# Moving a causal mask from TensorE to GpSimd selects, a norm's end to VectorE, and reordering the steps of a three-layer attention kernel

## What was changed

In S units the matmul that adds the large negative number to `attend` goes, with its table `future_t`. Instead GpSimd sets the future entries of `probs` to zero after the exponential (`zero_future`, a select by position), and `values` waits for it quad by quad. The softmax's sum is formed by `values`, so it sees the zeros. The end of the attention's norm, multiply by rstd and add the offset, becomes one VectorE instruction (`finish`) in place of two on GpSimd. The step lists of all five engines are written anew. On TensorE `transpose_o` moves into the next step, behind `first_scores`; scores and attends alternate; the tail's matmuls stand before the projections and right after `values`. The diff, cut (declarations and setup of removed tables, and wait lines of the same kind, left out):

```diff
             def attend(u, q):
                 last = nc.tensor.matmul(dst[:, :], packed[:, s, 1, q, :], spread[:, s, 0, :, q, :],
-                                        start=True, stop=l != SELF)
-                if l == SELF:
-                    last = nc.tensor.matmul(dst[:, :], ident_b[:, :],
-                                            future_t[:, :].unsqueeze(1).broadcast_to([128, BLOCKS, S]),
-                                            start=False, stop=True)
+                                        start=True, stop=True)
             def values(u):
                 for q in range(QUADS):
                     pe.wait_ge(exp_done.sem, exp_done(u, q + 1))
+                    pe.wait_ge(causal.sem, causal(u, q + 1))
 # TensorE
             def step(u):
+                transpose_o(u - 1)
+                select(u + 2, 0)
+                select(u + 2, 1)
+                score(u + 1, 0)
+                attend(u, 0)
+                score(u + 1, 1)
+                attend(u, 1)
+                tail(u - 1, 0)
+                score(u + 1, 2)
+                front_transpose(u + 3)
+                attend(u, 2)
+                score(u + 1, 3)
                 attend(u, 3)
-                score(u + 1, 3)
+                tail(u - 1, 1)
                 project_qk(u + 3)
                 values(u)
+                transpose_negmax(u + 1)
+                tail(u - 1, 2)
                 project_v(u + 3)
-                transpose_negmax(u + 1)
-                tail(u - 1, 1)
-                transpose_o(u)
                 first_scores(u + 3)
-                select(u + 3, 0)
-                select(u + 3, 1)
-                tail(u - 1, 2)
-                score(u + 2, 0)
-                attend(u + 1, 0)
-                attend(u + 1, 1)
-                score(u + 2, 1)
-                score(u + 2, 2)
-                tail(u, 0)
-                attend(u + 1, 2)
-                front_transpose(u + 4)
 # ScalarE
             def step(u):
+                pack(u + 2, 0)
+                mask_ctx(u + 3)
+                pack(u + 2, 1)
+                exponentials(u, 0)
+                tail_evac(u - 1, 0)
+                exponentials(u, 1)
+                evacuate_x_T(u + 3)
+                exponentials(u, 2)
                 exponentials(u, 3)
+                tail_evac(u - 1, 1)
                 high_parts(u + 3)
                 evacuate_o(u)
                 evacuate_negmax(u + 1)
                 evacuate_v(u + 3)
-                tail_evac(u - 1, 1)
-                mask_ctx(u + 4)
-                pack(u + 3, 0)
-                pack(u + 3, 1)
-                exponentials(u + 1, 0)
-                exponentials(u + 1, 1)
-                tail_evac(u, 0)
-                evacuate_x_T(u + 4)
-                exponentials(u + 1, 2)
 # VectorE
+            def finish(u):
+                if not exists(u) or layer_of(u) == OUTER:
+                    return
+                m = seq_of(u)
+                dve.wait_ge(norm.sem, norm(u))
+                dve.wait_ge(rstd_ready.sem, rstd_ready(u))
+                dst, beta, done = (x1, LN1B, x1_ready) if layer_of(u) == SELF else (x2, LN2B, x2_ready)
+                nc.vector.scalar_tensor_tensor(dst[:, m, :], scaled[:, :], rstd[:, 0:1], rows_sb[:, beta, :], ALU.mult,
+                                               ALU.add).then_inc(done.sem, 1)
             def step(u):
+                length_mask(u + 2, 3)
+                attention_out(u - 1, 5)
+                maxima(u + 1, 0)
+                finish(u - 1)
+                maxima(u + 1, 1)
+                prepare(u, SELF, 0)
+                maxima(u + 1, 2)
+                prepare(u + 4, CROSS, 0)
+                maxima(u + 1, 3)
                 split_maxima(u + 1, 0)
                 split_maxima(u + 1, 1)
                 low_parts(u + 3)
-                prepare(u + 2, SELF, 0)
-                prepare(u + 4, CROSS, 0)
                 prepare(u + 4, CROSS, 1)
+                tail_out(u - 2, 4)
+                prepare(u, SELF, 1)
+                tail_out(u - 1, 1)
+                tail_out(u - 1, 2)
+                length_mask(u + 3, 0)
                 attention_out(u, 0)
+                length_mask(u + 3, 1)
                 attention_out(u, 1)
-                length_mask(u + 3, 0)
+                tail_out(u - 1, 3)
                 attention_out(u, 2)
-                length_mask(u + 3, 1)
                 attention_out(u, 3)
-                prepare(u + 2, SELF, 1)
                 length_mask(u + 3, 2)
                 attention_out(u, 4)
-                length_mask(u + 3, 3)
-                attention_out(u, 5)
-                tail_out(u - 1, 1)
-                maxima(u + 2, 0)
-                tail_out(u - 1, 2)
-                maxima(u + 2, 1)
-                tail_out(u - 1, 3)
-                maxima(u + 2, 2)
-                maxima(u + 2, 3)
-                tail_out(u - 1, 4)
 # GpSimd
             def attention_rstd(u):
                 nc.gpsimd.tensor_tensor(rstd[:, :], var_eps[:, :], minus_half[:, :],
                                         ALU.pow).then_inc(rstd_ready.sem, 1)
-                pool.wait_ge(rstd_ready.sem, rstd_ready(u))
-                pool.wait_ge(norm.sem, norm(u))
-                nc.gpsimd.tensor_scalar(normed[:, :], scaled[:, :], rstd[:, 0:1], None,
-                                        ALU.mult).then_inc(normed_ready.sem, 1)
-                pool.wait_ge(normed_ready.sem, normed_ready(u))
-                ...
-                    nc.gpsimd.tensor_tensor(x2[:, m, :], normed[:, :], rows_sb[:, LN2B, :],
-                                            ALU.add).then_inc(x2_ready.sem, 1)
+            def zero_future(u, q):
+                if not exists(u) or layer_of(u) != SELF:
+                    return
+                pool.wait_ge(exp_done.sem, exp_done(u, q + 1))
+                view = probs[:, q, :].rearrange("p (j s) -> p j s", j=BLOCKS)
+                nc.gpsimd.affine_select(out=view, in_=view, compare_op=ALU.is_ge, fill=0.0, base=0,
+                                        pattern=[[0, BLOCKS], [1, S]], channel_multiplier=-1).then_inc(causal.sem, 1)
             def step(u):
                 tail_rstd(u - 3)
                 attention_rstd(u - 1)
+                cross_inputs(u - 1)
+                zero_future(u, 0)
+                zero_future(u, 1)
                 outer_inputs(u - 1)
-                cross_inputs(u - 1)
+                zero_future(u, 2)
+                zero_future(u, 3)
                 spread_first(u + 3)
 # SP
             def step(u):
-                store(u - 3)
                 put_length(u + 2, 0)
                 put_spread(u + 2)
                 put_length(u + 2, 1)
                 put_negmax(u + 1)
+                store(u - 2)
```

More of the change, by code:

```diff
@@ L168, in xattn_kernel @@
         future_s = sb("future_s", [128, 128], BF16)
-        future_t = sb("future_t", [128, 128], BF16)
         iota_t = sb("iota_t", [H, S])
@@ L212, in xattn_kernel @@
         scaled = sb("scaled", [128, D])
-        normed = sb("normed", [128, D])
         ctx_v = sb("ctx_v", [128, D])
@@ L301, in xattn_kernel @@
         rstd2_ready = event("rstd2_ready", {CROSS: 1, OUTER: 1})
-        normed_ready = event("normed_ready", {SELF: 1, CROSS: 1})
         normed2_ready = event("normed2_ready", {CROSS: 1, OUTER: 1})
+        causal = event("causal", {SELF: QUADS})
         first_ready = event("first_ready", {SELF: 1, CROSS: 1})
@@ L320, in tail_raises @@
             return tail_norm(w, 1)
-        N_POOL_SETUP = 7
+        N_POOL_SETUP = 6
         @block.tensor
@@ L765, in attention_out @@
                     dve.wait_ge(norm.sem, norm(u, 5))
-                    dve.wait_ge(normed_ready.sem, normed_ready(u - 1))
+                    dve.wait_ge(x1_ready.sem, x1_ready(u - 1))
+                    dve.wait_ge(x2_ready.sem, x2_ready(u - 1))
                     centre(scaled, y, mean_var, LN1G if l == SELF else LN2G, norm)
+            def finish(u):
[7 more added lines that the diff above has]
+                                               ALU.add).then_inc(done.sem, 1)
             def tail_out(w, part):
@@ L841, in attention_rstd @@
                 pool.wait_ge(eps_ready.sem, eps_ready(u))
+                pool.wait_ge(x1_ready.sem, x1_ready(u - 1))
+                pool.wait_ge(x2_ready.sem, x2_ready(u - 1))
                 nc.gpsimd.tensor_tensor(rstd[:, :], var_eps[:, :], minus_half[:, :],
                                         ALU.pow).then_inc(rstd_ready.sem, 1)
-                pool.wait_ge(rstd_ready.sem, rstd_ready(u))
-                pool.wait_ge(norm.sem, norm(u))
-                nc.gpsimd.tensor_scalar(normed[:, :], scaled[:, :], rstd[:, 0:1], None,
-                                        ALU.mult).then_inc(normed_ready.sem, 1)
-                pool.wait_ge(normed_ready.sem, normed_ready(u))
-                m = seq_of(u)
-                if layer_of(u) == SELF:
```

(9 more changed lines are left out.)

## The computation

```
def _mha(x, kv, Wq, Wk, Wv, mask, causal):
    energy = jnp.einsum('bhsk,bhtk->bhst', Q, K)
    lengths = jnp.sum(energy[:, :, 0, :] != 0, axis=-1)
    energy = jnp.where(cols[None, None, None, :] >= lengths[:, :, None, None], -jnp.inf, energy)
    if causal:
        energy = jnp.where(cols[None, :] > cols[:, None], -jnp.inf, energy)
    score = jax.nn.softmax(energy / jnp.sqrt(dk), axis=-1)
    out = jnp.einsum('bhst,bhtk->bhsk', score, V) * m
...
z = _mha(x, x, Wq1, Wk1, Wv1, mask0, causal=True)
x1 = _layernorm(x + z, ln1_g, ln1_b)
z = _mha(x1, context, Wq2, Wk2, Wv2, mask1, causal=False)
x2 = _layernorm(x1 + z, ln2_g, ln2_b)
z = jnp.maximum(x2 @ fc1_w.T + fc1_b, 0.0) * mask0
z = (z @ fc2_w.T + fc2_b) * mask0
x3 = _layernorm(x2 + z, ln3_g, ln3_b)
# third layer: attention of x3 to the context, then
x = context @ W_o.T + b_o + x3
return _layernorm(x, ln_gamma, ln_beta)
```

## The kernel as it stood

| | |
|---|---|
| median of 3 runs | 440.85 us (438.9 to 441.04) |
| the profiled execution | 439.48 us, span 437.8 us |
| TensorE busy, weight loads busy | 383.5 us (88%), 278.4 us (64%) |
| VectorE, ScalarE, GpSimd busy | 288.2 us (66%), 261.6 us (60%), 179.7 us (41%) |
| DMA, mean | 59 GB/s |

### Profiler output for the unedited kernel

How to read it: one execution, slowest core, us unless ns; L and a number is a source line. 1 busy time by engine, 2 the same in 40 slices (tenths; PEclk the granted TensorE clock), 3 DMA queues, 4 the chain that set the end, 5 groups by cost and what they waited for, 6 DMA issues and landing times. The chain is left out here.

```text
span 437.8 us, 10894 instructions
## 1 busy us (share of the span) xinstructions
PE 383.5 (88%) x3456; PEld 278.4 (64%) x3456; DVE 288.2 (66%) x1029; ACT 261.6 (60%) x614; POOL 179.7 (41%) x375
## 2 busy tenths in 40 slices
PE   0489999999999999989999899998999988999873
PEld 0356666767767666766766676766766765766642
DVE  7346666767677676766777667667667667656642
ACT  2135566666566566675676666666767756767640
POOL 4600322243462542534525436246254254453444
PEclk9999999999999999999999999999999999999986
DMA  5022334224123213213212312312312322312300
GB/s 168 1 61 57 84 82 107 43 61 107 41 50 68 42 42 75 50 40 63 59 43 59 64 41 53 72 42 57 66 39 56 68 49 57 71 43 53 73 14 19
DMA packets 22376, 25.62 MB, mean 59 GB/s; under 512 B 3888, under 2 KB 12848, under 8 KB 22320
## 3 DMA queue, kind: packets, MB, share of 16 engines
q1 hardware_dynamic: 22320, 24.92, 25.7%
HBM read 3.61 MB, written 1.05 MB: 11 GB/s over the span
## 5 line engine op out<-in xcount | busy, mean ns | idle before, releaser
L669 DVE TENSOR_REDUCE negmax<-score 128x4 f32<-128x512 f32 x192 | 129.6, 684 | 59.7 <-PE score L407 37.1
L538 ACT ACTIVATE probs<-attend 128x512 f32<-128x512 f32 x192 | 104.6, 599 | 12.5 <-PE attend L432 8.9
L599 ACT ACTIVATE packed<-pack,ones 128x512 fp32r<-128x512 f32 x96 | 66.1, 688 | 66.8 <-PE pack L384 66.3
L384 PE MATMUL pack<-parts,select_w 128*128 128x256 f32 x576 | 88.5, 296 | 0.7 <-DVE junk L709 0.2
L407 PE MATMUL score<-spread,packed 128*128 128x512 f32 x192 | 85.9, 464 | 3.4 <-DMA spread<-packed 1.5
L432 PE MATMUL attend<-spread,packed 128*128 128x512 f32 x192 | 83.8, 480 | 3.6 <-DMA spread<-negmax_T 2.6
L384 PEld LDWEIGHTS pack<-parts,select_w 128*128 128x128 f32 x576 | 75.6, 195 | 5.8 <-issue 5.8
L451 PE MATMUL o_bank<-probs,v_aug 128*32 128x128 f32 x1536 | 52.6, 278 | 0.0
L746 DVE RECIPROCAL recip<-o_bank 128x16 f32<-128x16 f32 x48 | 12.4, 257 | 54.8 <-PE o_bank L461 54.8
L911 POOL TENSOR_TENSOR first_q<-parts,head_mask 128x32 fp32r<-128x32 f32 x32 | 7.7, 241 | 98.3 <-DVE parts L697 98.3
L407 PEld LDWEIGHTS score<-spread,packed 128*128 128x128 f32 x192 | 37.6, 196 | 16.1 <-DVE negmax L669 12.0
(11 more groups left out here) (100 smaller groups left out, 603.2 us busy)
## 6 DMA issues: line engine op xcount, KB each, us to landing
spread<-packed SPq DMA_DIRECT2D x192, 96.0 KB
out_dram<-y_out SPq DMA_DIRECT2D x16, 64.0 KB, 1.5
spread<-negmax_T SPq DMA_DIRECT2D x48, 16.0 KB
rows_sb<-rows_dram SPq DMA_DIRECT2D x1, 704.0 KB, 5.0
w_sb<-weights_dram SPq DMA_DIRECT2D x1, 576.0 KB, 4.1
spread<-len_mask SPq DMA_DIRECT2D x32, 8.0 KB
packed<-len_mask SPq DMA_DIRECT2D x32, 8.0 KB
x_in<-x_dram SPq DMA_DIRECT2D x1, 512.0 KB, 3.9
```

Source lines behind the costliest of these rows:

```text
L384: last = nc.tensor.matmul(dst, select_w[:, term, 2 * half + q, :, :], pair, start=term == 0, stop=term == TERMS - 1)
L538: nc.scalar.activation(probs[:, q, :], attend_bank[q % 2][:, :], ACT.Exp, scale=float(DK) ** -0.5).then_inc(exp_done.sem, 1)
L599: nc.scalar.activation(packed[:, slot_of(f), :, 2 * half:2 * half + 2, :].rearrange("p a q s -> p q a s"), pack_bank[half][:, :].rearrange ...
L669: nc.vector.tensor_reduce(negmax[:, :].rearrange("p (j q) -> p j q", q=QUADS)[:, :, q], score_bank[q % 2][:, :].rearrange("p (j t) -> p j ...
```

## Measured

The edit saved 2.8% of the run time.

The changed kernel takes 428.13 us (median of 4 runs, 426.06 to 428.87) against 440.22 of the kernel before (4 runs): a ratio of 0.9721, 95% interval 0.9676 to 0.9765. It is 12.1 us faster, where 7.0 was forecast. The profiled execution took 428.61 us with a span of 426.8, 11.0 under the span of before.

A forecast was written before the change was run, and what follows sets the result against it. Chains from TensorE over other engines and back were taken to bound the units. Gains by kind of unit summed to 8.2 us, less 1.2 gave 7.0: 433.8 us forecast (chance 0.58), range 426 to 443.5.

The forecast's parts named there:

- The shorter chain: From o's transposition (L461) to x2's (L475): norm's end on VectorE cuts 4.71 us to 3.75, bounds 3.5 and 4.0.
- O after C: Six units of layer O following one of layer C: 8.37 us against 9.08 and 8.74, gaining 3.2 us together.
- S after C, counted 0: Ten units of layer S following layer C: 8.7 us against 8.73, as removed masks had stood in the x2 wait.
- The selects: GpSimd's zeroing of future probs in S units: 0.61 us each, values about 0.4 late, bounds 0 and 1.0.
- C after O: Nine units of layer C following layer O: 8.0 and 7.5 us against 8.35, 8.11 and 7.90, gaining 2.6 together.
- C and O after S, counted 0: Units of layer C or O following layer S, bound by the maxima or negmax: 7.52 us stays, no gain.
- S after S: Five units of layer S following layer S: 8.64 us falls to 8.2, gaining 2.0 us together.
- the fill: The start of the kernel: unit 0 loses its masks less its selects, gaining 0.4 us.
- the 1.2 taken back: Deduction from the summed 8.2 us gain, leaving 7.0, because an earlier walk came out up to 0.16 short.
- A: Rival: TensorE ends last, so all 14.7 us of masks and another 3.2 come off: 423 us, chance 0.08.
- C: Rival: the selects become the chain, gain gone at 0.85 us per select: 445 us and up, chance 0.13.
- B: Rival: GpSimd and VectorE contend, each of the last two selects losing 0.28 us: 442 us, no change, chance 0.21.

The follow-up runs named there:

- experiment 1: The kernel before with only the norm's end moved to VectorE, old masks and step orders kept: 426.78 us, ratio 0.9687.
- experiment 8: The changed kernel without the selects and their waits, causal mask of the probabilities left out: 423.22 us, ratio 0.961.
- experiment 2: The kernel before with selects in place of attend's masks, norm's end on GpSimd and old step orders kept: 445.09 us, ratio 1.0126.
- experiment 3: The kernel before with selects in place of masks and the norm's end on VectorE, old step orders kept: 432.36 us, ratio 0.9809.
- experiment 6: The kernel before with the new step orders alone, masks in attend and norm's end on GpSimd kept: 439.73 us, ratio 0.9996.
- experiment 4: The changed kernel with attend's masks back in place of the selects, new orders and norm's end on VectorE kept: 430.64 us, ratio 0.9775.
- Experiment 9: The kernel before with the norm's end on VectorE, plus first_scores moved ahead of transpose_o and length_mask ahead of the reciprocal: 422.65 us, ratio 0.9598.
- experiment 7: The kernel before without attend's 64 mask matmuls and nothing in their place: 435.79 us, ratio 0.9905.
- experiment 12: The changed kernel with transpose_negmax moved into the middle of values and its evacuation ahead of o's on ScalarE: 436.99 us, ratio 0.9927.

## Review

### Why the prediction was right, and where its sizes were off

The direction and the reason were right: units are bound by chains that leave TensorE and come back, the mask matmuls stood in the waits of such a chain, and the norm's end shortened it. The size was 5 us short, and the range held with 2.1 us to spare at its fast end, by terms that erred both ways. Step by step:

**The shorter chain.** 4.71 to 3.75 from L461 to L475 was forecast; 3.62 was measured in the changed kernel and 3.63 in experiment 1. O after C fell by 3.0 for 3.2 forecast. Experiment 1 shows the link by itself: 13.4 us. The prediction had each term of that (1.37, 3.75 and the old 3.00 make 8.12; 8.08 and 8.09 were measured), but it summed them only with the rest of the change, and so didn't say that this part carries the whole gain.

**S after C, counted 0.** The mechanism held: what the shorter chain brought (8.82 to 8.09 in experiment 1), the selects and the moved steps took back. But the forecast 8.7 came out at 8.56 in the unit shown, 0.13 of it in the chain; ten units make 1.5. One sign failed: TensorE's wait was to move from x2 to the selects here, but ahead of L470 it stayed (a mean of 0.72 in S after C, 0.70 before), and the 0.30 for the selects came on top. The sum itself, which walks these units through x2, had not asked for that.

**The selects.** 0.61 was forecast, 0.634 is the median; 0.30 of waiting in an S after C for 0.35; 4.9 us in all (experiment 8) for 5.5. The 0.35 holds in the new orders alone: in the old ones the same wait was 0.59 to 0.66 (experiments 2 and 3). So selects in place of masks lose 5 us in the old orders and gain at most 2.5 in the new ones.

**C after O.** Of 3.6 us 2.6 were forecast. In the unit shown above the first attend ended at 271.23, 3.64 after the values (3.65 forecast), and what follows took 4.21 for 4.3. The forms without masks hit 7.5; 8.35 and 8.11 became 7.83 to 7.92, not 8.0. That this comes from the orders is shown: the mean of the kind is 7.85 with the norm's end on GpSimd (experiment 6) and 7.76 with masks (experiment 4), but 8.14 in the old orders (experiment 1).

**C and O after S, counted 0.** This is the step that failed. "7.52 stays" rested on one row, a C after S, but only three C after S of before stood at 7.52. Three stood at 7.97 to 7.99, one at 7.74, and the four O after S at 7.73. The three at 7.52 did stay; the others went to 7.46 to 7.72, 1.7 us together. Cutting all units, not one of each kind, would have shown it. Experiment 9 makes the two moves on `first_scores` and `length_mask` the cause for O after S (7.77 to 7.49).

**S after S, the fill, and the 1.2 taken back.** S after S gave 1.3 for 2.0, the fill 1.0 for 0.4. The walk was not short in the changed kernel: each of its steps above is within 0.15, on the long side. So the 1.2 was a correction in the wrong direction, and the prediction shows no row for it. Of the 4.0 between -7.0 and the -11.0 of the spans, S after C and the units after S make 3.2, the correction 1.2, C after O and the fill 1.6, and O after C, S after S, O after O and the end take back 2.2 (rounded terms). The comparison of medians shows 1.1 more than the two spans.

**O after O, +0.9.** Not forecast, and I read no cause into it: the sum of these six units lies between 42.3 and 46.3 over all the kernels here, and between 42.5 and 45.0 in experiments 2 and 1, whose edits leave these units' own work as it was.

**The rivals.** A falls by experiment 7: with the masks simply gone the kernel takes 436, not 425. C falls by the select's 0.634, where 0.85 would have eaten the gain. B's price, 0.28 on each of the last two selects, isn't there (maximum 0.859, median 0.634); its rule holds, mostly with the sides exchanged, see below.

### What to carry to other kernels

Cut the trace into every single unit, not one of each kind, and walk the chain that leaves the busiest engine and returns: here one link of it, 1.1 us shorter, gave 13 us, while 14.7 us of matmuls taken off an engine that is busy for 88% gave 4. Price a bundle of edits part by part before summing it: one part carried all, and the bundle was no faster than that part alone (428.1 against 426.8, a difference within the noise) and slower than it with two moves added (422.7). A step that is moved to fill one wait may have been filling another: ask for each kind of unit what it covers where it stands.

### What the runs showed of the hardware

Where a select and a small VectorE instruction on SBUF meet, mostly the VectorE instruction pays. The split of the maxima, 128x16, took a mean of 175 and 170 ns in the kernel before (L682, L679). In the changed kernel:

```profile
L677 DVE TENSOR_TENSOR negmax_parts<-negmax,negmax_parts 128x16 fp32r<-128x16 f32 x48 | 14.5, 303 | 1.7
L674 DVE CAST negmax_parts<-negmax 128x16 fp32r<-128x16 f32 x48 | 10.6, 221 | 1.6
```

Without the selects (experiment 8) it is back:

```profile
L676 DVE TENSOR_TENSOR negmax_parts<-negmax,negmax_parts 128x16 fp32r<-128x16 f32 x48 | 8.4, 176 | 1.6
L673 DVE CAST negmax_parts<-negmax 128x16 fp32r<-128x16 f32 x48 | 8.4, 175 | 1.6
```

Single cases in order of time, from three S units of the changed kernel:

```profile
53.21 0.35 DVE L772 SCALAR_TENSOR_TENSOR x<-scaled,rstd,rows_sb 128x128 f32<-128x128 f32 x1 [0.22 <-POOL rstd L851]
53.29 1.35 POOL L907 TENSOR_SCALAR_AFFINE_SELECT probs<-probs 128x512 f32<-128x512 f32 x2 [0.19 <-ACT probs L533]
...
64.01 0.63 POOL L907 TENSOR_SCALAR_AFFINE_SELECT probs<-probs 128x512 f32<-128x512 f32 x1 [0.28 <-ACT probs L533]
64.05 0.62 DVE L677 TENSOR_TENSOR negmax_parts<-negmax,negmax_parts 128x16 fp32r<-128x16 f32 x1
...
282.21 1.22 POOL L907 TENSOR_SCALAR_AFFINE_SELECT probs<-probs 128x512 f32<-128x512 f32 x2 [0.29 <-ACT probs L533]
282.46 0.41 DVE L674 CAST negmax_parts<-negmax 128x16 fp32r<-128x16 f32 x1
282.91 0.55 DVE L677 TENSOR_TENSOR negmax_parts<-negmax,negmax_parts 128x16 fp32r<-128x16 f32 x1
```

Each slow instruction of the split ends 0.03 to 0.05 after a select does (64.67 after 64.64, 283.46 after 283.43; 282.87 after the first of the pair, at 282.82 if the two are equal), and so do all 26 of the 96 that took more than 0.2 us: it waits the select out rather than sharing with it. The select can pay too: 5 of the 64 took 0.70 to 0.86, and all five ran beside the norm's end, L772; in the first pair above the two selects take 1.35 for 1.22. The Trainium skill (Trainium Architecture — The Big Picture, section What this means for kernel authors) says that VectorE and GpSimd share one pair of SBUF ports by an exclusive lock and not by a split of bandwidth; these rows agree, with up to 0.45 us for an instruction of 0.17. The maxima, which read PSUM, keep their mean of 687 ns (684 in the earlier trace rows). In the changed kernel this cost little, since the split's result is wanted only behind `values` (TensorE's weight load waits for it once, 0.8 us); in experiment 12 it was wanted inside.
